# Window attention block in fp32: PSUM banks and steps reordered, turned rows sent whole, second norm in eight operations a unit

## The chip, the cores and the metric

One core of a Trainium2 chip. The metric is the device time of one execution in microseconds (us); lower is better. The core has five engines that run their own instruction queues and meet through semaphores: TensorE (PE, with its weight loads shown as PEld), VectorE (DVE), ScalarE (ACT), GpSimd (POOL) and SyncE (SP), which here issues nearly all DMA transfers.

## What is computed

A Swin-like block on x of shape (4, 256, 256, 96), all fp32. The image is shifted by 4 and cut into windows of 8x8 tokens. With `_ln` a norm over the 96 channels:

```python
h = _ln(win, ln1_g, ln1_b)
q, k, v = h @ wq + bq, h @ wk + bk, h @ wv + bv      # 3 heads of 32
attn = softmax(q k^T / sqrt(32))                     # inside a window of 64 tokens
win = win + (attn v) @ wo + bo
h2 = _ln(win, ln2_g, ln2_b)
win = win + gelu(h2 @ w1 + b1) @ w2 + b2             # 96 -> 384 -> 96
```

## The kernel before, in words

**Units.** A unit is 16 windows (1024 tokens), kept as 8 tiles of 128 tokens by 96 channels in one slot of `stream`. There are 256 units in 16 batches of 16. Every engine runs, per batch, 16 attention steps and then 16 MLP steps. The order of work on each engine is the order of the program text; nothing is scheduled at run time. Engines wait with `wait_ge` on a semaphore; `wait_apart` (L229) is a wait of its own followed by a count.

**Attention step u** is a pipeline over three units: back = u, middle = u + 1, front = u + 2. PE (L690): `scores` of the middle, three `transpose_probs` and later `attend` and two `project_out` of the back, and `project_qk` (four parts) and `project_v` (two parts) of the front between them. ACT (L828): copies the transposed probabilities, the four q/k parts, the attended values `oT` and the two halves of v out of PSUM, makes the exponentials, copies the rounded upper part of the next normed unit (`copy_hT_upper`, L781), and in some steps makes the first norm of a unit of the next batch (`normalise1`, L770, eight operations). DVE (L1088): per head maximum and shift of the middle's scores, then three sums, their reciprocal, two additions of the projected output into `stream` (`add_attention`), the statistics of the second norm (eight operations) and, in 9 of the 16 steps, one more piece of work: the statistics of a loaded unit after steps 2 to 4, or a 32x32-block transpose (`turn_h1`, `turn_h2`) after steps 5, 8, 9, 10, 11 and 13. POOL (L521): scales the probabilities (three operations), subtracts the upper part to get the lower one (`copy_hT_lower`), and finishes the statistics of the norms.

**Eight PSUM banks** (L149 to L157) are shared between these products, and each product waits for whoever reads its bank last. The second half of the projected output lies in bank 6, where the first half of v lies too, so `project_out(u, 1)` waits for ACT's copy of that half (L680).

**MLP step j.** PE (L752): `up` of a unit in two halves of three banks, `down` in two halves. ACT (L913): the GELUs of the second half of unit j, the upper copy of the turned unit j + 2, the GELUs of the first half of unit j + 1, and `normalise1` of a unit of the next batch. DVE (L1161): second norm of unit j + 3 (`normalise2`, then `scale2`, each one operation over 128x768), its turn, the turn of a first norm, statistics, the lower part of unit j + 2, and two additions (`add_mlp`). POOL adds the bias b2 and makes the other half of the lower part.

**Turned rows.** To get channels onto partitions, DVE transposes 32x32 blocks in SBUF, SP sends the result to DRAM and fetches it back with the axes exchanged. The second norm is sent as three transfers (`send_turned`, L278) and fetched as one in 4 KB pieces (`fetch_turned`, L285); the first norm is sent as one (`send_h1`, L296) and fetched as three (`fetch_h1`, L303). In the MLP stage SP's order per unit is: send, store the finished unit (two transfers for a left half row, six for a right one), `send_h1`, fetch (L323 to L329).

## Time and profile before

| | us |
|---|---|
| median of 3 runs | 5499.32 (5499.07 to 5499.84) |
| the profiled execution, its own time | 5499.27 |
| its span in the trace | 5495.1 |
| busy: PE, PEld | 4849.6 (88%), 4009.3 (73%) |
| busy: DVE, ACT, POOL | 4037.0 (73%), 3956.6 (72%), 3805.3 (69%) |
| DMA: busy share of the 16 engines | 38% |

The table is an average over two stages that alternate 16 times. No engine is full, so the time is set by who waits for whom; the shares alone don't tell it. A batch in the middle takes some 339 us: about 183 us of attention and 155 us of MLP.

### The profile page before, as it was taken

Reading aid. Unit: us, or ns where it says so; the run is one execution under the profiler, and the core shown is the slowest. Engines: PE = TensorE matmul, PEld = TensorE weight load, DVE = VectorE, ACT = ScalarE, POOL = GpSimd, SP = SyncE. Lnnn points to the kernel's source line nnn. Section 1 sums busy time; section 2 is a strip of 40 time slices with the busy share of each in tenths; the row PEclk is TensorE's granted clock in tenths of the full one; section 3 lists DMA queues with packets and bytes.
Section 4 is the critical chain, followed back from the end, with each engine's and each line's share of the span. In section 5 each row is a group of like instructions: output and inputs, shape, how many; then the busy total and the mean of one; then the engine's idle time right before and its main releaser. Section 6 shows DMA issues by size and latency. Waiting matters only on the chain.

```text
span 5495.1 us, 291417 instructions
## 1 busy us (share of the span) xinstructions
PE 4849.6 (88%) x109308; PEld 4009.3 (73%) x109308; DVE 4037.0 (73%) x9010; ACT 3956.6 (72%) x8309; POOL 3805.3 (69%) x4329
## 2 busy tenths in 40 slices
PE   6898889899898888988989888898988989888888
PEld 4777777777777777777777777777777777777777
DVE  7868768687686876868767687776877768677686
ACT  6877667686676767768677686776867677676776
POOL 6767757677575876757767577675776757767576
PEclk9999999999999999999999999999999999999999
DMA  4353433434334243343433434234342343523334
GB/s 122 112 149 95 121 104 96 145 90 122 104 99 139 89 131 102 104 132 93 133 93 112 127 92 141 87 111 126 91 144 88 114 121 89 151 88 115 112 93 148
DMA packets 443044, 622.24 MB, mean 113 GB/s; under 512 B 46009, under 2 KB 352538, under 8 KB 442586
## 3 DMA queue, kind: packets, MB, share of 16 engines
q1 hardware_dynamic: 441024, 617.92, 37.9%
q14 instruction: 449, 3.68, 0.2%
q10 hardware_dynamic: 1562, 0.50, 0.0%
q8 instruction: 9, 0.15, 0.0%
HBM read 309.96 MB, written 308.28 MB: 113 GB/s over the span
## 4 chain that ended last, share of the span: by engine, by line
PE 23%; DVE 20%; issue 17%; ACT 17%; DMA 9%; SPq 6%; POOL 5%; ACTq 2%; DVEq 1%; POOLq 0%
PE psum L732 8%; DVE row_max L1012 5%; DMA turned_rows<-probs 4%; PE psum L684 4%; ACT hT_upper L788 4%; DVE stats L958 3%; SPq L276 3%; PE psum L718 3%; DMA oT<-turned_rows 3%; PE psum L655 3%; POOL rstd L425 2%; DVE probs L1019 2%; DVE normed L1055 2%; PE psum L608 2%; PE psum L641 2%
## 5 line engine op out<-in xcount | busy, mean ns | idle before, releaser
L385 POOL TENSOR_TENSOR probs<-probs,prob_inv 128x512 f32<-128x512 f32 x771 | 782.7, 1044 | 1042.0 <-DVE prob_inv L1035 1042.0
L1041 DVE TENSOR_TENSOR stream<-stream,psum 128x384 f32 (+1 forms) x1024 | 551.3, 549 | 783.9 <-PE psum L684 484.8
L777 ACT ACTIVATE normed<-stream,shift,rstd 128x96 f32 (+1 forms) x2176 | 809.4, 462 | 76.5 <-POOL shift L434 43.0
L806 ACT ACTIVATE gelu_odd<-psum 128x512 f32<-128x512 f32 x768 | 403.5, 597 | 553.5 <-PE psum L655 553.4
L425 POOL TENSOR_TENSOR rstd<-variance,minus_half 128x16 f32<-128x16 f32 (+2 forms) x249 | 781.5, 3138 | 20.2
L684 PE MATMUL psum<-wo_w,oT 128*64 128x96 f32 x8192 | 460.4, 256 | 337.4 <-ACT v L811 337.2
L958 DVE BATCH_NORM_STATS2 stats<-stream 128x6 f32 (+2 forms) x4224 | 716.8, 243 | 42.2 <-DVE stream L1041 20.4
L684 PEld LDWEIGHTS psum<-wo_w,oT 128*64 128x64 f32 x8192 | 362.6, 139 | 422.7 <-ACT v L811 385.5
L732 PE MATMUL psum<-w_w,gelu_odd 128*64 128x96 f32 x12288 | 566.9, 255 | 112.8 <-ACT gelu_odd L860 112.7
L732 PEld LDWEIGHTS psum<-w_w,gelu_odd 128*64 128x64 f32 x12288 | 543.1, 143 | 162.7 <-issue 162.7
L732 PEld LDWEIGHTS psum<-w_w,gelu_even 128*64 128x64 f32 x12288 | 535.6, 142 | 125.5 <-issue 125.5
L732 PE MATMUL psum<-w_w,gelu_even 128*64 128x96 f32 x12288 | 559.4, 253 | 74.9 <-ACT gelu_even L860 74.4
L1019 DVE TENSOR_TENSOR probs<-psum,row_max 128x512 f32<-128x512 f32 x771 | 533.0, 691 | 26.6
L1012 DVE TENSOR_REDUCE row_max<-psum 128x8 f32<-128x512 f32 x771 | 520.6, 675 | 16.4 <-PE psum L641 16.4
L1027 DVE TENSOR_REDUCE prob_sum<-probs 128x8 f32<-128x512 f32 x771 | 488.5, 677 | 44.7 <-ACT probs L817 41.6
L817 ACT ACTIVATE probs<-probs 128x512 f32<-128x512 f32 x771 | 470.2, 625 | 65.5 <-DVE probs L1019 61.6
L482 POOL TENSOR_TENSOR stream<-stream,b_all 128x768 f32 (+1 forms) x256 | 498.2, 1949 | 18.9 <-POOL rstd L425 13.8
L860 ACT ACTIVATE gelu_odd<-psum 128x512 f32<-128x512 f32 x768 | 407.2, 587 | 94.8 <-PE psum L718 86.6
L608 PE MATMUL psum<-hT_upper,qk_split_upper 128*96 128x512 f32 x1032 | 448.2, 434 | 22.3 <-POOL hT_lower L393 22.3
L475 POOL TENSOR_TENSOR h2T_odd_lower<-oT,h2T_odd_upper 96x512 fp32r<-96x512 f32 x112 | 146.1, 1305 | 434.8 <-ACT h2T_odd_upper L869 434.8
L860 ACT ACTIVATE gelu_even<-psum 128x512 f32<-128x512 f32 x768 | 406.2, 588 | 37.4 <-PE psum L718 28.0
L608 PE MATMUL psum<-hT_lower,qk_split_upper 128*96 128x512 f32 x1032 | 409.2, 397 | 0.0
(99 smaller groups left out, 11078.6 us busy)
## 6 DMA issues: line engine op xcount, KB each, us to landing
turned_rows<-probs SPq DMA_DIRECT2D x624, 128.0 KB
turned_rows<-probs SPq DMA_DIRECT2D x208, 384.0 KB, 2.8
stream<-in_x SPq DMA_DIRECT2D x272, 192.0 KB, 3.1
h_raw_even<-turned_rows SPq DMA_DIRECT2D x390, 128.0 KB
h_raw_odd<-turned_rows SPq DMA_DIRECT2D x387, 128.0 KB
out<-stream SPq DMA_DIRECT2D x256, 192.0 KB
stream<-in_x SPq DMA_DIRECT2D x272, 180.0 KB
out<-stream SPq DMA_DIRECT2D x256, 180.0 KB
```

The costliest lines, as they stand in the source:

```text
L385: nc.gpsimd.tensor_tensor(block_h, block_h, inv, ALU.mult).then_inc(probs_ready, 1)
L425: nc.gpsimd.tensor_tensor(flat(rstd), variance[:, 0:n], minus_half[:, 0:n], ALU.pow)\
L482: nc.gpsimd.tensor_tensor(now, now, b2_all[:, :].unsqueeze(1).to_broadcast((P, TILES, C)), ALU.add).then_inc(b2_added, 1)
L608: last = nc.tensor.matmul(psum[0:C, QK_BANKS[n], :], qk_split[w][:, which, :], hT_split[h][:, group * SHARES:(group + 1) * SHARES], start= ...
L684: last = nc.tensor.matmul(psum[WT * side:WT * (side + 1), O_BANKS[g], t * C:(t + 1) * C], oT[:, c * P + WT * side:c * P + WT * (side + 1)] ...
L732: last = nc.tensor.matmul(psum[WT * side:WT * (side + 1), DOWN_BANKS[part], t * C:(t + 1) * C], gelu[parity][:, j, c * P + WT * side:c * P ...
L777: last = nc.scalar.activation(normed1[:, t, :], stream[:, slot, t * C:(t + 1) * C], ACT.Identity, bias=shift1[:, index, t:t + 1], scale=rs ...
L860: nc.scalar.activation(in_rows[:, 2 * part:2 * part + 2, :, :], psum[:, UP_BANKS[part][j], :].rearrange("p (b t i) -> p b t i", b=2, i=BLOCK),
L958: last = nc.vector.bn_stats(stats[:, index, c, :], stream[:, slot, c * C:(c + 1) * C])
L1012: nc.vector.tensor_reduce(row_max[:, h, :], psum[:, S_BANKS[h], :].rearrange("p (t k) -> p t k", k=WT), AXIS.X, ALU.max).then_inc(max_step, 1)
L1019: nc.vector.tensor_tensor(probs[:, buffer, h, :, :], psum[:, S_BANKS[h], :].rearrange("p (t k) -> p t k", k=WT), row_max[:, h, :].unsqueez ...
L1041: nc.vector.tensor_tensor(part, part, psum[:, banks[g], 0:GROUP], ALU.add).then_inc(added, 1)
```

## The change

PSUM banks move: v to (5, 6), the projected output to (2, 3), and the waits with them. ACT makes the first exponential ahead of the q/k copies, and splits the upper copy: its first half goes ahead of the second pair of q/k copies, its second half behind the copies of v. POOL makes its first lower half ahead of the probabilities. In the MLP, ACT puts the copy of the turned unit between two halves of `normalise1`, behind both groups of GELUs; DVE makes the lower part between the two additions and the second norm in eight operations with two per-partition scalars each; SP fetches a turned unit ahead of the last three stores and of `send_h1`. Turned rows travel as one transfer each way, for which the channels are held in another order and the rows of the weights are exchanged alike on the host. The diff, cut to its core:

```diff
-        turned_dram = nc.dram_tensor("turned_rows", (RING, CBLOCKS, BLOCK, TBLOCKS, RUN), ...
+        turned_dram = nc.dram_tensor("turned_rows", (RING, P, SEG), ...
...
-        V_BANKS = (6, 5)
-        O_BANKS = (3, 6)
+        V_BANKS = (5, 6)
+        O_BANKS = (2, 3)
...
+            def channel_major(rows):
+                return rows.rearrange("(t c) (b x) -> (c b) t x", c=BLOCK, b=CBLOCKS)
...
-                for cb in range(CBLOCKS):
-                    sp.dma_start(turned_dram[place, cb].rearrange("c t x -> t c x"),
-                                 source[:, RUN * cb:RUN * (cb + 1)]).then_inc(h2_left, 16)
+                sp.dma_start(turned_dram[place], source).then_inc(h2_left, 16)
...
-                sp.dma_start(raw, turned_dram[place].rearrange("b c t x -> (b c) (t x)"))\
+                sp.dma_start(raw.rearrange("q (t x) -> q t x", t=TBLOCKS), channel_major(turned_dram[place]))\
...
-                sp.dma_start(turned1_dram[slot].rearrange("b p x -> p b x"),
-                             source.rearrange("p (b x) -> p b x", b=CBLOCKS)).then_inc(h1_left, 16)
+                sp.dma_start(turned1_dram[slot], source).then_inc(h1_left, 16)
...
-                for cb in range(CBLOCKS):
-                    sp.dma_start(h_raw[parity][BLOCK * cb:BLOCK * (cb + 1), :].rearrange("c (t x) -> c t x", t=TBLOCKS),
-                                 turned1_dram[slot, cb].rearrange("(t c) x -> c t x", c=BLOCK))\
-                        .then_inc(h1_back[parity], 16)
+                sp.dma_start(h_raw[parity][0:C, :].rearrange("q (t x) -> q t x", t=TBLOCKS),
+                             channel_major(turned1_dram[slot])).then_inc(h1_back[parity], 16)
...
-                    store(batch_row + i // 2, i % 2)
+                    store(batch_row + i // 2, i % 2, slice(0, 3))
+                    fetch_late(batch + i + 4, n)
+                    if i % 2:
+                        store(batch_row + i // 2, 1, slice(3, 6))
                     if i >= 2:
                         send_h1(batch + BATCH + i + 1, turned1_late)
-                    fetch_late(batch + i + 4, n)
...
+                    copy_hT_lower(batch + s + 3, (s + 3) % 2, 0)
                     normalise_probs(batch + s + 1, (s + 1) % 2)
-                    copy_hT_lower(batch + s + 3, (s + 3) % 2)
+                    copy_hT_lower(batch + s + 3, (s + 3) % 2, 1)
...
                     if g == 0:
+                        need(shift_done, HEADS * (u - 1) + 2)
+                    else:
                         need(oT_copied, 2 * (u - 1))
-                    else:
-                        need(shift_done, HEADS * (u - 1) + 2)
...
-                need(v_copied, 2 * (u + 1))
+                need(v_copied, 2 * u + 1)
...
                 if h == 0:
-                    pe.wait_ge(qk_copied, 4 * (u + 1) + 2)
+                    wait_apart(pe, qk_copied, 4 * (u + 1) + 2)
+                    pe.wait_ge(attn_added, 2 * u + 1)
                 elif h == 1:
                     pe.wait_ge(qk_copied, 4 * (u + 1) + 3)
                 else:
-                    pe.wait_ge(attn_added, 2 * u + 1)
+                    pe.wait_ge(attn_added, 2 * u + 2)
...
                 wait_apart(pe, pt_copied, HEADS * (u + 1))
-                wait_apart(pe, attn_added, 2 * u + 2)
+                wait_apart(pe, v_copied, 2 * (u + 2))
...
                 if g == 0:
+                    wait_apart(pe, qk_copied, 4 * (u + 2) + 2)
                     pe.wait_ge(oT_copied, 2 * (u + 1))
-                else:
-                    pe.wait_ge(v_copied, 2 * (u + 2) + 1)
...
+                if not absent(middle):
+                    exps(middle, 1 - half, 0)
                 if not absent(front):
                     copy_qk(front, 0)
                     copy_qk(front, 1)
                 if not absent(middle):
-                    exps(middle, 1 - half, 0)
+                    exps(middle, 1 - half, 1)
                 if not absent(back):
                     copy_oT(back, 0)
                     copy_oT(back, 1)
                 if not absent(middle):
-                    exps(middle, 1 - half, 1)
                     exps(middle, 1 - half, 2)
+                copy_hT_upper(u + 3, 1 - half, 0)
                 if not absent(front):
                     copy_qk(front, 2)
                     copy_qk(front, 3)
-                copy_hT_upper(u + 3, 1 - half)
-                if not absent(front):
                     copy_v(front, half, 0)
                     copy_v(front, half, 1)
+                copy_hT_upper(u + 3, 1 - half, 1)
...
-                def mlp_step(j, odd):
+                def mlp_step(j, odd, norm):
                     gelus(batch + j, odd, 1)
+                    gelus(batch + j + 1, 1 - odd, 0)
+                    if norm:
+                        normalise1(batch + BATCH + j + 1, j + 1, range(TILES // 2))
                     copy_h2T_upper(batch + j + 2, odd)
-                    gelus(batch + j + 1, 1 - odd, 0)
+                    if norm:
+                        normalise1(batch + BATCH + j + 1, j + 1, range(TILES // 2, TILES))
...
-                nc.vector.tensor_tensor(normed2[:, :, :],
-                                        stream[:, slot_of(u), :].rearrange("p (t c) -> p t c", c=C),
-                                        mean2[:, index, :].unsqueeze(2).to_broadcast((P, TILES, C)),
-                                        ALU.subtract).then_inc(centre2_step, 1)
-
-            def scale2(b, u, index):
-                dve.wait_ge(centre2_step, (BATCH - AHEAD) * b + index - AHEAD + 1)
-                nc.vector.tensor_tensor(normed2[:, :, :], normed2[:, :, :],
-                                        rstd2[:, index, :].unsqueeze(2).to_broadcast((P, TILES, C)),
-                                        ALU.mult).then_inc(ln2_ready, 1)
+                for t in range(TILES):
+                    last = nc.vector.tensor_scalar(
+                        normed2[:, t, :], stream[:, slot_of(u), t * C:(t + 1) * C],
+                        mean2[:, index, t:t + 1], rstd2[:, index, t:t + 1], ALU.subtract, ALU.mult)
+                last.then_inc(ln2_ready, 1)
...
                     statistics1(batch + BATCH + AHEAD + j, AHEAD + j, batch_row + BATCH_ROWS + row, half)
+                    add_mlp(batch + j, 0)
                     copy_h2T_lower(b, j + 2, parity)
-                    add_mlp(batch + j)
+                    add_mlp(batch + j, 1)
```

## Rows read from the trace of the kernel before

**Rows 1.** Windows: stretch, length, busy (count) of PE PEld DVE ACT POOL; granted clock; DMA.

```profile
2466.70:2610.90 144.20, 129.72 (x4058) 103.62 (x4056) 119.27 (x290) 114.84 (x232) 112.88 (x131) 1.00 0.32 94
2622.00:2777.10 155.10, 140.95 (x1827) 120.78 (x1828) 103.69 (x211) 103.69 (x230) 106.23 (x121) 0.97 0.46 138
```

**Rows 2.** Waits: engine, line, waited for; us in total, times, longest.

```profile
POOL probs L385 <- DVE prob_inv L1035: 1042.0, 256, 24.9
...
ACT h2T_odd_upper L869 <- DMA oT<-turned_rows: 366.1, 107, 7.6
PE psum L684 <- ACT v L811: 337.2, 255, 6.0
...
ACT h2T_even_upper L869 <- DMA h_raw_odd<-turned_rows: 209.5, 81, 4.8
```

**Rows 3.** Timeline of PE, one attention step: start, length, what, idle before.

```profile
2533.05 0.88 PE L684 MATMUL psum<-wo_w,oT 128*64 128x96 f32 x16 [0.76 <-ACT v L811]
2533.93 1.28 PE L641 MATMUL psum<-kT,qT 32*64 32x64 f32 x96
2535.14 1.53 PE L655 MATMUL psum<-ident,probs 128*128 128x128 f32 x12
...
2543.76 0.88 PE L684 MATMUL psum<-wo_w,oT 128*64 128x96 f32 x16 [0.76 <-ACT v L811]
2544.57 1.28 PE L641 MATMUL psum<-kT,qT 32*64 32x64 f32 x96
```

**Rows 4.** Timeline of ACT in the same step.

```profile
2535.84 1.57 ACT L806 ACTIVATE gelu_odd<-psum 128x512 f32<-128x512 f32 x3 [2.46 <-PE psum L655]
...
2542.18 1.15 ACT L788 ACTIVATE hT_upper<-h_raw_odd 96x512 fp32r<-96x512 f32 x2
2543.22 0.87 ACT L811 ACTIVATE v<-psum 128x384 f32<-128x384 f32 x2
2543.96 2.98 ACT L777 ACTIVATE normed<-stream,shift,rstd 128x96 f32 x8
```

**Rows 5.** Timeline of DVE in the same step.

```profile
2534.08 0.56 DVE L1041 TENSOR_TENSOR stream<-stream,psum 128x384 f32 x1 [1.01 <-PE psum L684]
2534.79 1.38 DVE L958 BATCH_NORM_STATS2 stats<-stream 128x6 f32 x8 [0.15 <-DVE stream L1041]
2536.08 0.67 DVE L1012 TENSOR_REDUCE row_max<-psum 128x8 f32<-128x512 f32 x1
2536.79 0.69 DVE L1019 TENSOR_TENSOR probs<-psum,row_max 128x512 f32<-128x512 f32 x1
```

**Rows 6.** Groups of DVE: count, busy us, mean ns of one, idle before.

```profile
L1055 DVE TENSOR_TENSOR normed<-stream,mean 128x768 f32 (+1 forms) x208 | 305.8, 1470 | 28.3 <-issue 23.4
...
L1062 DVE TENSOR_TENSOR normed<-normed,rstd 128x768 f32<-128x768 f32 x208 | 275.0, 1322 | 18.5
...
L1072 DVE STREAM_TRANSPOSE probs<-normed 128x768 f32<-128x768 f32 x208 | 203.5, 978 | 113.2 <-DMA turned_rows<-probs 84.8 <-DVE normed L1062 28.4
...
L976 DVE TENSOR_SCALAR gelu_even<-gelu_odd,ln_cols 96x384 f32<-96x384 f32 x1 | 0.4, 406 | 0.0
```

**Rows 7.** Timeline of DVE and POOL in an MLP step.

```profile
2687.21 2.58 DVE L1062 TENSOR_TENSOR normed<-normed,rstd 128x768 f32<-128x768 f32 x1
...
2687.13 1.85 POOL L482 TENSOR_TENSOR stream<-stream,b_all 128x768 f32 x1
```

**Rows 8.** Timeline of SP's issues, one unit of the MLP stage.

```profile
2691.12 1.78 SPq L282 DMA_DIRECT2D turned_rows<-probs  x3
2693.45 4.28 SPq L276 DMA_DIRECT2D out<-stream  x6
...
2698.89 0.32 SPq L288 DMA_DIRECT2D oT<-turned_rows  x1
```

**Rows 9.** DMA issues: count, KB each, median us to landing.

```profile
turned_rows<-probs SPq DMA_DIRECT2D x208, 384.0 KB, 2.8
...
oT<-turned_rows SPq DMA_DIRECT2D x112, 384.0 KB, 3.6
```

More of the change, by code:

```diff
@@ L768, in absent, with normalise1, copy_hT_upper @@
                 return isinstance(u, int) and u < 0
[L770 to L774 removed]
+            def normalise1(u, index, tiles=range(TILES)):
+                if tiles[0] == 0:
+                    wait_apart(act, rstd1_ready, u + 1)
+                    if not (isinstance(u, int) and u == 0):
+                        wait_apart(act, h1_turned, u)
                 slot = u % SLOTS if isinstance(u, int) else u & (SLOTS - 1)
[L776 removed]
+                for t in tiles:
                     last = nc.scalar.activation(normed1[:, t, :], stream[:, slot, t * C:(t + 1) * C], ACT.Identity,
                                                 bias=shift1[:, index, t:t + 1], scale=rstd1[:, index, t:t + 1])
[L779 to L789 removed]
+                if tiles[-1] == TILES - 1:
+                    last.then_inc(ln1_ready, 1)
+            def copy_hT_upper(u, parity, g):
+                if g == 0:
+                    wait_apart(act, h1_back[parity], 8 * (u - parity) + 16)
+                if not (isinstance(u, int) and u == 0):
+                    act.wait_ge(qk_done, 4 * (u - 1) + 2 * g + 2)
+                tokens = slice(g * SHARES, (g + 1) * SHARES)
+                nc.scalar.activation(hT_split[0][0:C, tokens], h_raw[parity][0:C, tokens], ACT.Copy)\
+                    .then_inc(hT_upper_copied, 1)
             def copy_qk(u, n):
@@ L1205 @@
     for name in _INS:
-        a = np.ascontiguousarray(inputs[name])
+        a = np.asarray(inputs[name])
+        if name in _CHANNEL_ROWS:
+            a = np.swapaxes(a.reshape(CBLOCKS, BLOCK, -1), 0, 1).reshape(a.shape)
+        a = np.ascontiguousarray(a)
         arrays[f"in_{name}"] = a
```

77 lines of the change are left out of this document (31 added, 46 removed).

## The prediction

> **What bounds the kernel now.** I read the windows of the two stages first [rows 1]. They show no engine full in either: thirteen attention steps of a batch take 144.20 us with PE busy for 129.72, so PE, the fullest, idles for 14.48. The MLP stage takes 155.10 with PE busy for 140.95, idle for 14.15, and there its granted clock is 0.97 of full. If that shortfall is all spent at the lower level (1.2 of 2.4 GHz), 6% of the stretch, 9.3 us, ran at half speed and cost 4.65. If PE never waited, a batch would be 14.48 + 14.15 + 4.65 = 33.3 us shorter. That is the ceiling.
>
> The waits then say who PE waits for [rows 2]. In attention it is one wait in each of 255 steps: the second half of the projected output waits for ACT's copy of v, 337.2 us in all. In the MLP, ACT's copies of the turned unit wait for the fetch, 366.1 us in 107 units and 209.5 in 81, or 3.4 and 2.6 us each; the GELUs behind them on ACT are what PE then lacks. POOL is no bound of attention: it waits 1042.0 us for DVE's reciprocals, 4.1 us in each of 256 steps.
>
> The timelines of one step show why the wait is there. From one second half of the output to the next are 10.71 us (2533.05 to 2543.76), 0.76 of it waiting; PE's own work is thus 9.95 [rows 3]. A loop through ACT closes at the same length: from that half to the scores 0.88, to the transposes 1.21, 0.70 until ACT starts its copies (L806, at 2535.84), 7.38 in which ACT works without a pause until its copy of v (2543.22), and 0.54 until PE goes on [rows 3, 4]. The sum is 10.71. ACT's order and the bank of v set the step.
>
> **Attention, part by part.** The output's halves move to banks 2 and 3, so neither waits for v any more. The scores wait instead for the first copy of v (bank 5), with everything that PE does in the step queued behind. This takes the 0.88 out of the loop. ACT's upper copy is split, and its second half, half of 1.15, goes behind v [rows 4]. The loop becomes 10.71 - 0.88 - 0.57 = 9.26, below PE's 9.95: a plain step goes to 9.95.
>
> But the first exponential now stands ahead of the q/k copies. ACT is ready for it at 2535.84 + 1.57 = 2537.41; DVE's shift ends at 2536.79 + 0.69 = 2537.48 [rows 4, 5]. So there is no slack: whatever DVE does between two steps goes into the loop at full length. After steps 2 to 4 these are eight statistics, 1.38 [rows 5], and the loop is some 10.7. After six other steps it is a turn, 0.98 [rows 6], and the loop is some 10.3. After steps 8, 10 and 12 ACT also has `normalise1`, 2.98 [rows 4]; its work per step is 2543.96 - 2535.84 = 8.12, with the norm 11.1, so it is 1.15 late and the loop some 10.4 (a DVE turn falls under this delay where both meet). The thirteen steps of the window thus give three plain ones at 9.95, three at 10.7, four at 10.3 and three at 10.4, together 134.4 instead of 144.2: 9.8 us less in a batch.
>
> The other edits here I cost at nothing. PE's new waits (the first transposition and the third for DVE's additions, the output for the second q/k copy, the values' product for the older v) each come after work that is done earlier. The third has the least cover: DVE's second addition ends 1.59 after the output half starts (2534.64 against 2533.05), the transposition starts 0.88 + 1.21 + some 0.9 (two thirds of the row of transposes, whose end overlaps) after it, 2.99; the cover is 1.4 us [rows 3, 5]. POOL's halves move by one product each, inside its 4.1 us of waiting. ACT's wait for the fetched unit now has the second q/k copies and v queued behind; this matters at the 15 starts of a batch, where PE already waits up to 6.0 us on the same path [rows 2]. The loop is shorter by 1.4 there and these copies are longer by about as much, so I take zero. One fetch instead of three saves SP issues that nobody waits for.
>
> **MLP, part by part.** In the unit shown, SP issues the send at 2691.12 in three pieces (1.78), six stores (4.28), `send_h1`, and only at 2698.89 the fetch, 7.77 later [rows 8]. After the change the send is one issue (0.32, as the row of the fetch), half of the stores (2.14) lie inside its landing of 2.8 [rows 8, 9], and the fetch leaves some 3.5 us after the send started: 4.3 earlier. In a unit with two stores it is about 2 earlier. `send_h1`, now behind the fetch and the last three stores, leaves at about 3.5 + 0.3 + 2.2 = 6.0, no later than before. The fetch reads pieces of 1 KB where it read 4 KB. No row shows this; the bounds are the 2.8 of a send in 1 KB pieces and twice the 3.6 of the fetch. I take 3.6, as its bytes and partitions are the same [rows 9].
>
> The second norm was two operations of 1.470 and 1.322 us [rows 6], 2.79. The eight new ones have no row. The cheap end is a quarter of the 384-column operation of their kind, 0.10 each, 0.8 in all [rows 6]; the dear end is ACT's eight of the same shape with two per-partition operands, 2.98 [rows 4]. I take 1.38, the eight 96-column operations on DVE [rows 5]: 1.4 saved. They are off PE's path except through the turned unit, so this counts there only.
>
> Together a turned unit is back 3.4 to 5.7 us earlier. ACT also asks for it later, behind another group of GELUs and half of a norm (1.5). The mean waits of 3.4 and 2.6 go, and the longest, 7.6, nearly [rows 2]. ACT's half norm ahead of the copy is covered: ACT is busy for 103.69 of 155.10 in this stage, as is DVE [rows 1]. Then PE is the bound, at 155.10 - 18.8 = 136.3. I keep 2.8 for the starts and ends of the stage: 16 us less in a batch.
>
> **Sum.** 9.8 + 16 = 25.8 a batch; times 16 is 413. The span of 5495.1 becomes 5082; with the 4.2 us around it the execution comes to 5086. The profiled execution is within 0.1 us of the median, so I say 5090.
>
> **The rivals.** *PE never waits.* DVE's pieces between the steps would have to fit; the loop's lack of slack speaks against it. 16 x 33.3 = 533 less: 4966. Chance 0.12.
>
> *The wait only moves.* The scores wait for the same copy of v, and if DVE or POOL delay ACT by another 0.7 us per step, attention stays at 144 and only the MLP gains: 5499 - 256 = 5243. For it speaks that DVE and ACT are busy for 119 and 115 of 144 and both in series [rows 1]; against it, that the loop's arithmetic closed to 0.01. Chance 0.17.
>
> *POOL shuts the eight operations out.* One row shows the second norm operation at 2.58 against its mean of 1.32, begun 0.08 after POOL's addition of 1.85 [rows 6, 7]: it ended 0.81 after POOL's (2689.79 against 2688.98). Eight operations can be held anew each. With two such holds a unit's norm is 1.38 + 2 x 1.85 = 5.1; DVE's 103.69 / 16 = 6.5 a step [rows 1] becomes 6.5 - 2.8 + 5.1 = 8.8, over PE's 136.3 / 16 = 8.5, and with its own waits for PE about 9.0: the MLP gains 8, not 16. A fetch at its dear end of 7.2 gives about the same. 16 x (9.8 + 8) = 285 less: 5214. Chance 0.12. The Trainium skill bears on this in SBUF — State Buffer, Who interferes with whom: VectorE and GpSimd share a pair of SBUF ports as a lock for a whole instruction, for two SBUF inputs as for a tensor-scalar operation in its two-port mode. By that rule the holds stay as they were for the two operations and can only grow in number; the row agrees with the lock, and none here shows it for the new form.
>
> *Slower: the transposes wait for DVE.* The third one (L653) now waits for the second addition. If DVE ends it over 1.4 us later than in the row, PE stands for the rest. To undo 25.8 us in 16 steps it must be 3.0 late in every step; at 4 late, 2.6 x 256 = 666 more, less 413: about 5752. DVE's idle in the thirteen steps, 24.9 us or 1.9 each [rows 1], speaks against it. Chance 0.06. That gains and new waits cancel has 0.03.
>
> **How the numbers follow.** The forecast, 5090, keeps 0.50. Its own bounds are 5000 (the pieces on DVE hide by half, the MLP at 136.3) and 5180 (attention gains 6, the MLP 14). The range takes in the first three rivals but for their outer edges: 4960 to 5280. A measurement here tells 0.2%, 11 us, from no change. Faster: 0.50 + 0.12 + 0.17 + 0.12 = 0.91; same 0.03; slower 0.06.
>
> **What would show it.** Right: the row of waits for v at the output gone; plain steps at 9.95 and those after statistics near 10.7; ACT's waits for the fetch below 1 us a unit; MLP stretches near 139 with the clock at 1.00; eight norm operations in about 1.4. Wrong: the same 11.1 a step with the scores waiting for ACT (the second rival); MLP steps at 9 with DVE in the chain (the third); PE waiting at the transposes for DVE's addition (the fourth).

## The result and the profile after

The changed kernel takes 5355.76 us, median of 4 runs (5352.56 to 5361.70); the kernel before, run beside it on the same chip, 5499.58. The ratio is 0.974 (95% interval 0.9729 to 0.9752): 144 us faster, where 409 were forecast and the range ended at 5280. The profiled execution has a span of 5356.1.

The windows of the two stages are read first, with the columns of [rows 1], for the same batch: thirteen attention steps, then the MLP stage.

```profile
2405.24:2542.36 137.12, 130.87 (x4059) 102.70 (x4057) 119.48 (x292) 111.59 (x231) 112.34 (x132) 1.00 0.34 99
2552.97:2705.57 152.60, 140.20 (x1824) 118.21 (x1825) 111.96 (x290) 106.42 (x230) 97.89 (x121) 0.98 0.43 142
```

The attention steps went from 144.20 to 137.12, 7.1 of the 9.8 us forecast. The MLP went from 155.10 to 152.60, 2.5 of 16, and its granted clock is still below full. Added over all 16 batches (from the scores of the first full step on; each stage taken from its first product to the next stage's first, the last one to the end of the span), attention lost 92.5 us, from 2939.3 to 2846.8, and the MLP 47.8, from 2497.4 to 2449.6.

The waits of after, with the columns of [rows 2], say what became of what was to go.

```profile
POOL hT_lower L391 <- ACT hT_upper L791: 964.1, 238, 28.9
...
ACT normed L779 <- POOL shift L432: 326.7, 86, 6.0
...
ACT normed L779 <- DVE probs L1011: 185.1, 95, 3.2
...
PE psum L719 <- DVE h2T_even_lower L1080: 136.8, 80, 3.8
...
ACT h2T_odd_upper L873 <- DMA oT<-turned_rows: 0.4, 2, 0.2
```

PE's wait for v at the projected output (337.2 in [rows 2]) is gone (its scores now wait 146.0 us for v, some 106 of it at the starts of batches), and so are ACT's waits for the fetch of the turned unit: 366.1 and 209.5 became 0.4. In their place stands `normalise1` on ACT (L779): it waits 326.7 us for POOL's `shift`, the last operation of a first norm's statistics, and 185.1 for DVE's turn `probs`, which frees the buffer that `normalise1` writes. PE feels it in the fourth line: 136.8 us of waiting for the lower part that DVE makes from ACT's late copy. POOL too waits no longer for DVE's reciprocals but for ACT's upper half; attention's 4 us of idle on POOL only moved to the operation that now comes first in its order.

One step of the MLP as the timeline shows it, ACT first, then POOL and PE; the columns are start, length, what, idle before:

```profile
2610.01 1.14 ACT L873 ACTIVATE h2T_odd_upper<-oT 96x512 fp32r<-96x512 f32 x2
...
2618.53 1.54 ACT L779 ACTIVATE normed<-stream,shift,rstd 128x96 f32 x4 [3.07 <-POOL shift L432]
2619.98 1.14 ACT L873 ACTIVATE h2T_even_upper<-h_raw_odd 96x512 fp32r<-96x512 f32 x2
...
2611.32 1.29 POOL L473 TENSOR_TENSOR h2T_odd_lower<-oT,h2T_odd_upper 96x512 fp32r<-96x512 f32 x1 [6.99 <-ACT h2T_odd_upper L873]
2612.58 0.23 POOL L404 TENSOR_TENSOR mean_gap<-stats 128x16 f32<-128x16 f32 x1
...
2614.71 2.91 POOL L423 TENSOR_TENSOR rstd<-variance,minus_half 128x16 f32<-128x16 f32 x1
2617.77 0.22 POOL L432 TENSOR_TENSOR shift<-minus_mean,rstd 128x16 f32<-128x16 f32 x1
...
2614.15 4.18 PE L733 MATMUL psum<-w_w,gelu_even 128*64 128x96 f32 x96 [0.26 <-ACT gelu_even L864]
...
2624.12 1.12 PE L733 MATMUL psum<-w_w,gelu_odd 128*64 128x96 f32 x21 [0.24 <-ACT gelu_odd L864]
```

These rows close a loop, a chain of waits that ends where it began. From ACT's copy to POOL's lower half is 1.31 (2610.01 to 2611.32); to the statistics 1.26; to `shift` 5.19; to ACT's half norm 0.76; to the next copy, behind that half norm, 1.45. The sum is 9.97, and from `down` to `down` on PE is 9.97 too (2614.15 to 2624.12). POOL can't begin its statistics before its lower half, that half needs ACT's copy, and the copy now stands behind a norm that needs the statistics.

POOL makes these statistics for two units at a time. In the step before, ACT's norm waits for DVE instead; the rows of ACT and DVE there, up to the copy at 2610.01:

```profile
2599.95 1.13 ACT L873 ACTIVATE h2T_even_upper<-h_raw_odd 96x512 fp32r<-96x512 f32 x2
...
2608.56 1.54 ACT L779 ACTIVATE normed<-stream,shift,rstd 128x96 f32 x4 [3.08 <-DVE probs L1011]
...
2600.60 0.69 DVE L1080 TENSOR_TENSOR h2T_even_lower<-h_raw_odd,h2T_even_upper 96x512 fp32r<-96x512 f32 x1 [2.62 <-ACT h2T_even_upper L873]
2601.21 0.54 DVE L1047 TENSOR_TENSOR stream<-stream,psum 128x384 f32 x1
2601.87 4.21 DVE L1062 TENSOR_SCALAR normed<-stream,mean,rstd 128x96 f32 x8
2606.33 0.98 DVE L1073 STREAM_TRANSPOSE probs<-normed 128x768 f32<-128x768 f32 x1 [0.24 <-DVE normed L1062]
2607.23 0.94 DVE L1011 STREAM_TRANSPOSE probs<-normed 128x768 f32<-128x768 f32 x1
```

This is a second loop through the same half norm: copy, DVE's lower part, an addition, the eight operations, two turns, half norm, next copy, 10.06 from copy to copy, with 4.21 of it the eight operations.

From `down` to `down` on PE, the distance is 8.41 in the first four steps of the batch, which is what PE needs; over the whole batch it is 8.41 four times, then 11.82, 9.37, 9.97, 8.41, 13.56, 9.18, 9.98, 10.08, 9.96, 8.41 and 7.21.

The eight operations as a group of DVE, with the columns of [rows 6]:

```profile
L1062 DVE TENSOR_SCALAR normed<-stream,mean,rstd 128x96 f32 (+1 forms) x1664 | 717.1, 501 | 19.5 <-issue 12.2 <-POOLq L441 4.4
```

And in the timeline a second unit of them on DVE, then what POOL does beside the first, that of 2601.87:

```profile
2612.12 2.29 DVE L1062 TENSOR_SCALAR normed<-stream,mean,rstd 128x96 f32 x8 [0.31 <-issue]
...
2601.26 1.29 POOL L473 TENSOR_TENSOR h2T_even_lower<-h_raw_odd,h2T_even_upper 96x512 fp32r<-96x512 f32 x1 [1.40 <-ACT h2T_even_upper L873]
2602.51 1.83 POOL L480 TENSOR_TENSOR stream<-stream,b_all 128x768 f32 x1
```

717.1 us over 208 units are 3.45 a unit, where 1.38 was taken and the two operations had 2.79 [rows 6]. Beside POOL's two long operations eight take 4.21; beside the small ones of the statistics (from 2612.58) 2.29; the shortest of all units is 1.99.

### The profile page after: what moved, and what is told of

It is laid out like the page before. It is cut to its first block, busy times and chain, and to the rows that moved or that the text cites. A ratio compares the mean times of both kernels' runs of the same rounds, so it can differ in the third digit from the quotient of the medians.

```text
span 5356.1 us, 292993 instructions
## 1 busy us (share of the span) xinstructions
PE 4868.4 (91%) x109308; PEld 3957.0 (74%) x109308; DVE 4139.9 (77%) x10258; ACT 3941.3 (74%) x8309; POOL 3642.9 (68%) x4329
## 4 chain that ended last, share of the span: by engine, by line
PE 30%; POOL 21%; issue 18%; ACT 10%; DVE 9%; DMA 4%; ACTq 2%; DVEq 2%; SPq 2%; POOLq 1%
POOL rstd L423 9%; PE psum L609 7%; PE psum L733 5%; POOL probs L384 4%; PE psum L719 4%; PE psum L626 4%; PE psum L657 3%; DMA h_raw_odd<-turned_rows 3%; PE psum L685 3%; PE psum L672 3%; ACT normed L779 3%; DVE normed L1062 2%; DVE stream L1047 2%; DVE stats L964 2%; ACTq L779 2%
## 5 line engine op out<-in xcount | busy, mean ns | idle before, releaser
L779 ACT ACTIVATE normed<-stream,shift,rstd 128x96 f32 (+1 forms) x2176 | 828.1, 459 | 519.9 <-POOL shift L432 326.7
L391 POOL TENSOR_TENSOR hT_lower<-h_raw_odd,hT_upper 96x512 fp32r<-96x512 f32 x258 | 329.2, 1276 | 676.8 <-ACT hT_upper L791 672.9
L809 ACT ACTIVATE gelu_odd<-psum 128x512 f32<-128x512 f32 x768 | 423.0, 597 | 439.6 <-PE psum L657 432.9
L1062 DVE TENSOR_SCALAR normed<-stream,mean,rstd 128x96 f32 (+1 forms) x1664 | 717.1, 501 | 19.5 <-issue 12.2
L733 PEld LDWEIGHTS psum<-w_w,gelu_even 128*64 128x64 f32 x12288 | 511.3, 137 | 59.5 <-issue 59.5
L733 PE MATMUL psum<-w_w,gelu_even 128*64 128x96 f32 x12288 | 535.2, 247 | 11.0 <-ACT gelu_even L864 10.8
L391 POOL TENSOR_TENSOR hT_lower<-h_raw_even,hT_upper 96x512 fp32r<-96x512 f32 x260 | 332.5, 1279 | 292.1 <-ACT hT_upper L791 291.2
L657 PE MATMUL psum<-ident,probs 128*128 128x128 f32 x3072 | 473.7, 292 | 62.7 <-POOL probs L384 41.0
L864 ACT ACTIVATE gelu_odd<-psum 128x512 f32<-128x512 f32 x768 | 421.8, 589 | 100.7 <-PE psum L719 78.7
L642 PE MATMUL psum<-kT,qT 32*64 32x64 f32 x24672 | 345.8, 230 | 161.6 <-ACT v L814 146.0
L480 POOL TENSOR_TENSOR stream<-stream,b_all 128x768 f32 (+1 forms) x256 | 470.3, 1839 | 21.3 <-POOL rstd L423 13.8
```

The lines of the kernel that those rows point to most:

```text
L391: nc.gpsimd.tensor_tensor(lower[:, tokens], h_raw[parity][0:C, tokens], upper[:, tokens], ALU.subtract).then_inc(hT_copied, 1)
L657: last = nc.tensor.transpose(psum[:, PT_BANKS[h], quad * P:(quad + 1) * P], probs[:, buffer, h, 2 * quad:2 * quad + 2, :].rearrange("p a k ...
L733: last = nc.tensor.matmul(psum[WT * side:WT * (side + 1), DOWN_BANKS[part], t * C:(t + 1) * C], gelu[parity][:, j, c * P + WT * side:c * P ...
L779: last = nc.scalar.activation(normed1[:, t, :], stream[:, slot, t * C:(t + 1) * C], ACT.Identity, bias=shift1[:, index, t:t + 1], scale=rs ...
L1062: last = nc.vector.tensor_scalar(normed2[:, t, :], stream[:, slot_of(u), t * C:(t + 1) * C], mean2[:, index, t:t + 1], rstd2[:, index, t:t ...
```

## The experiments

The theory: in the MLP the new order on ACT puts the waits of `normalise1` ahead of the copy of the turned unit, and the loops that this closes took the gain. The rivals: the eight operations are held by POOL and set the pace; or the fetch, the banks or the early exponential didn't give what they were counted for. Each kernel is the changed one with the edit shown, unless it says otherwise; ratios are to the kernel before, run beside it.

**The copy ahead of the whole norm.**

```diff
                     gelus(batch + j + 1, 1 - odd, 0)
-                    if norm:
-                        normalise1(batch + BATCH + j + 1, j + 1, range(TILES // 2))
                     copy_h2T_upper(batch + j + 2, odd)
                     if norm:
-                        normalise1(batch + BATCH + j + 1, j + 1, range(TILES // 2, TILES))
+                        normalise1(batch + BATCH + j + 1, j + 1)
```

> The changed kernel with one edit: in ACT's MLP step the copy of the turned unit stands ahead of all of the first norm instead of behind its first half. Theory A: in the changed kernel the first norm's waits (for POOL's statistics 326.7 us, for DVE's turn 185.1 us) stand ahead of the copy, and this is what holds the MLP at 152.6 us a batch. Then the stage falls to about 140 us and the time to some 5155 us (16 x 12.5 less than 5356). Theory B: the eight operations of the second norm, 3.45 us a unit, hold DVE and with it the stage. Then the time stays within 30 us of 5356. Theory C: the fetch in 1 KB pieces comes late. Then ACT's copies wait for the fetch by about what they no longer wait for the norm, and the time stays within 30 us too.

5178.29 us, 0.9412 (0.9395 to 0.9429): 178 us less than the changed kernel. The window of the same MLP stage and two rows of ACT's timeline in it:

```profile
2476.62:2618.24 141.62, 137.15 (x1825) 118.19 (x1825) 113.73 (x290) 108.98 (x230) 101.11 (x121) 0.99 0.46 153
...
2526.84 1.15 ACT L873 ACTIVATE h2T_odd_upper<-oT 96x512 fp32r<-96x512 f32 x2
2529.90 2.98 ACT L779 ACTIVATE normed<-stream,shift,rstd 128x96 f32 x8 [1.91 <-DVE probs L1009]
```

The norm still waits, but the copy is through before it. The MLP over 16 batches falls by 176 us, from 2449.6 to 2273.6, which is all of the difference. PE's wait for DVE's even lower part falls from 136.8 to 6.0 us, so its new place between the two additions, which this edit leaves alone, is not the cause. The theory is shown, by an edit that moves one group of instructions past another and doesn't touch DVE's eight operations (676.6 us in this run).

**The second norm in two operations again**, in the changed kernel and with the copy first. The edit is the removed half of the diff at `normalise2` and `scale2`.

> The changed kernel with the second norm on DVE back in two operations over the whole unit. Theory A: DVE's norm is one link of the loop that runs through ACT's copies once in two steps, so 0.5 to 0.7 us a unit is worth about half of that a step: some 4 us a batch, 5290 us. Theory B: DVE is the bound of the MLP; the stage falls to about 140 us and the time to some 5160 us.

> The kernel with the copy first (5178 us), with the second norm on DVE in two operations. In the changed kernel these two cost 154 us where a loop of two steps ran through them. Theory: with the copy first that loop is gone, so the form of the norm is worth little: within 40 us of 5178. Rival: DVE's norm holds the MLP by itself (through the turn and POOL's blocked operations); then the time rises by over 100 us.

5509.93, ratio 1.0014 (1.0004 to 1.0023), and 5268.34, 0.9567 (0.9551 to 0.9583). Both theories of the first run forecast a gain, and it lost; the second run lies between its two. The form is worth 154 and 90 us, although DVE is busy no longer with the two operations than with the eight: (407.6 + 227.7) / 208 = 3.05 us a unit in the first of these. So what the form gives lies elsewhere. ACT's wait for POOL's `shift` is 466.9 us where the changed kernel has 326.7, and 218.2 where the copy-first one has 128.4.

**The early exponential and the banks, each undone.** The first puts `exps(middle, 1 - half, 0)` behind `copy_qk(front, 1)` again. The second, with the copy first, takes the banks of v and of the output and PE's waits from the kernel before.

> The changed kernel with ACT's first exponential behind the first pair of q/k copies again, as it stood before. Theory A: ahead of these copies it waits for DVE's first shift, at full length in the 9 steps that follow an extra piece on DVE; behind them 1.1 us of the wait is covered, so these steps go from about 10.6 to 10.0 and the time falls by some 70 us, to 5285. Rival: what DVE does later (the sums need all exponentials) then closes the loop, or the copies were not ready in time, and the time stays within 15 us of 5356 or rises.

5380.89, 0.9793 (0.9767 to 0.9820). That is 25 us more than the changed kernel, but the early exponential is worth less. Of the 21 us between the two profiled executions only 6.6 lie in attention; 12.5 lie in the MLP, where this run has three batches at 156.4 to 156.8 us instead of 152.7, which the edit doesn't explain. Plain steps go from 9.85 to 9.99 up to 10.20 to 10.23, two of the three steps after statistics from 10.53 to 10.37, and the step after the first turn stays at 10.62: it pays where DVE is early and costs where DVE is late.

> The kernel with the copy first (5178 us), with the banks of v and of the output and PE's waits for them as before (6, 5 and 3, 6). Theory: the second half of the output and the scores are in ACT's loop again, 0.88 us longer: steps of 9.88 go to about 10.1 to 10.2, those of 10.5 to about 11.4, some 9 us a batch and 5320 us in all. Rival: ACT's order (first exponential and upper copy) is what shortened the step; then the time stays within 30 us of 5178.

5251.78, 0.9537 (0.9521 to 0.9553): 73 us more than with the copy first, and all of it in attention (2915.7 against 2841.8). With the old banks but the other edits, PE's wait for v at the output is down to 155.1 us in 63 steps from the 337.2 of [rows 2]: the other edits had taken away about half of that wait. The loss is about half of the 142 us that the theory of this run forecast.

**The old MLP, and the transfers alone.** The first has all orders of the MLP and the two operations as before, with the new attention and the single transfers. The second is the kernel before with nothing but the single transfers and the order of channels that they need.

> The changed kernel with all orders of the MLP stage as before (second norm in two operations, SP's, ACT's and DVE's orders), only the attention changes and the single transfers kept. If the MLP's orders are worth the 3 us a batch that the two traces show, the time is about 5356 + 48 = 5404. If the single transfers alone shorten the MLP's round trip (the send's landing now 2.3 us and one issue instead of three), the stage is at 150 or below and the time at 5320 or below, which would say that the new orders cost time.

> The kernel before with single transfers and the channels in their order, and no other edit. Theory (three pieces a send cost SP 1.78 of issue and 0.5 of landing, on a path where ACT waited 3.4 and 2.6 us a unit for the fetch): MLP from 155.5 to about 149 a batch, attention as before at 183, 5395. Rival (the transfers were hidden, and what the MLP gained with the old orders came from elsewhere): 5480 or more.

5281.65, 0.9601 (0.9584 to 0.9618), and 5417.85, 0.9845 (0.9829 to 0.9862). With them the change comes apart into three: transfers alone 1 to 0.9845, 85 us less; attention's orders and banks on top, 0.9845 to 0.9601, 134 less; the MLP's orders and the eight operations on top of that, 0.9601 to 0.974, 76 **more**. And since the same without the eight operations is 1.0014, the reordered MLP alone costs some 227 and the eight give 151 of it back. The transfers were the whole gain of the MLP: 2497.4 to 2375.7 with them alone. They also cost 38.9 in attention (2939.3 to 2978.2), at the starts of batches, whose first two steps take 17.83 and 12.33 instead of 16.01 and 11.67. The MLP's new orders do gain once the copy is first: 2273.6.

Why the transfers are worth so much stands in SP's waits, before and then with the changed kernel, and in SP's issues for one unit before:

```profile
SPq L234 <- DMA turned_rows<-probs: 239.7, 118, 4.5
...
SPq L233 <- DMA turned_rows<-probs: 29.9, 22, 2.0
```

```profile
2699.39 1.81 SPq L282 DMA_DIRECT2D turned_rows<-probs  x3
2701.76 1.79 SPq L276 DMA_DIRECT2D out<-stream  x2
2703.95 1.04 SPq L300 DMA_DIRECT2D turned_rows<-probs  x1
2707.20 0.33 SPq L288 DMA_DIRECT2D h_raw_odd<-turned_rows  x1
```

SP is through with its other issues at 2704.99 and stands until 2707.20 for the landing of the three pieces, 7.7 us after the first was issued. By the trace's semaphore events the three pieces land 6.7 us after the first issue (median of 255), the single transfer of the same 384 KB 2.3. The pieces also lay otherwise in DRAM; number and layout weren't tried apart. From a send's first issue to its fetch are 7.13 us after a left half row and 8.02 after a right one before (medians over the MLP stages), 3.83 and 6.19 with the transfers alone, 3.04 and 3.21 in the changed kernel.

**SP's order undone**, with the copy first:

```diff
-                    store(batch_row + i // 2, i % 2, slice(0, 3))
-                    fetch_late(batch + i + 4, n)
-                    if i % 2:
-                        store(batch_row + i // 2, 1, slice(3, 6))
+                    store(batch_row + i // 2, i % 2)
                     if i >= 2:
                         send_h1(batch + BATCH + i + 1, turned1_late)
+                    fetch_late(batch + i + 4, n)
```

> The kernel with the copy first (5178 us), with SP's order of the MLP as before: all stores and the send of the first norm ahead of the fetch. The prediction counted up to 4.3 us a unit of earlier fetch here as what frees the MLP. If that holds, ACT's copies wait for the fetch again by 1 to 3 us in every second unit and the MLP goes from 141.6 to some 148 us, the time to about 5280. If the single transfers and the later place of the copy on ACT are enough, the time stays within 25 us of 5178.

5162.24, 0.9374 (0.9358 to 0.9390), 16 us less than with the fetch ahead. Its fetches leave 3.81 and 6.19 us after the send, as with the transfers alone, against 3.04 and 3.21. With the copy first, the part of the earlier fetch that SP's order brings is worth nothing.

**The start of a batch.** The rows of SP and ACT there, in the kernel before and then in the changed one:

```profile
2772.24 9.57 SPq L276 DMA_DIRECT2D out<-stream  x8
2786.35 1.37 SPq L310 DMA_DIRECT2D h_raw_odd<-turned_rows  x3
...
2790.08 1.15 ACT L788 ACTIVATE hT_upper<-h_raw_odd 96x512 fp32r<-96x512 f32 x2 [4.62 <-DMA h_raw_odd<-turned_rows]
```

```profile
2700.71 9.52 SPq L275 DMA_DIRECT2D out<-stream  x8
2716.65 0.35 SPq L308 DMA_DIRECT2D h_raw_odd<-turned_rows  x1
...
2720.55 0.63 ACT L791 ACTIVATE hT_upper<-h_raw_odd 96x512 fp32r<-96x512 f32 x1 [7.80 <-DMA h_raw_odd<-turned_rows]
```

SP issues the fetch only after the last stores have landed and its own loop has turned. From the last issue of a store to the fetch are 4.54 us before (2781.81 to 2786.35) and 6.42 after. By SP's instructions in the trace the stores land 1.2 us after their last issue in both, and the loop's turn takes some 2.5 in both; the changed kernel has 2.0 more at the head of the loop, where no wait is seen to end. ACT waits 7.80 instead of 4.62, with q, k and v queued behind it. The first step of a batch (scores to scores, median) went from 16.01 to 17.36. In this experiment, with the copy first, SP fetches that unit ahead of the last stores, and no longer in step 0:

```diff
+                    if i == BATCH - 2:
+                        for ready in h2T_ready:
+                            wait_apart(sp, ready, batch + BATCH - 1)
+                        fetch_h1(batch + BATCH + 3, 1)
                     store(batch_row + i // 2, i % 2)
```

> The kernel with the copy first (5178 us) with one more edit: SP fetches the unit that the first attention step of a batch needs while the last stores of the batch before are still to be issued, instead of behind the wait for all stores and the loop's end. Theory: the 17.5 us of a batch's first step (16.0 before the change) are ACT's wait for this fetch, and the change made it longer because the second q/k copies and those of v now stand behind it. Then the first step falls to about 11 us and the time by 15 x 6.5 = 100 us, to some 5080. Rival: the start of a batch is held by something else (table load, loop ends of the engines, the clock); then the first step stays above 15 us and the time within 20 us of 5178.

5041.95, 0.9153 (0.9138 to 0.9168): 136 us less, all in attention (2841.8 to 2706.9). The rows at the same place show the fetch ahead of the eight stores, and ACT goes on without a pause; the first step is 9.86, where the theory took 11:

```profile
2552.95 0.36 SPq L308 DMA_DIRECT2D h_raw_odd<-turned_rows  x1
2553.86 8.63 SPq L275 DMA_DIRECT2D out<-stream  x8
...
2564.82 0.65 ACT L796 ACTIVATE hT_upper<-h_raw_odd 96x512 fp32r<-96x512 f32 x1
```

**Shorter statistics on POOL.** To the last kernel SP's old MLP order; then, on top, POOL finishing the second norm's statistics for two units at a time (`if j in (2, 4, 6, 8)`, `finish2(call, batch + at, at, 2)`) instead of four; then the two operations in that one.

> Copy first, the next batch's first unit fetched early, and SP's MLP order of before. The fetch order was worth -16 us with the copy first (5162 against 5178), the early fetch -136. If the two are separate: 5042 - 16 = 5026, MLP 140.3 a batch, attention 167.5. Rival: the stores of before's order now stand between the fetch of a unit and the early fetch at the batch's end, and give back the 16: 5042 or a little more.

> As the one above, and POOL finishes the second norm's statistics for two units at a time after steps 2, 4, 6 and 8, where it finished four after steps 2 and 6. Theory (the MLP stalls that are left stand behind POOL's long finishes: steps 4, 5 and 8 to 10 are over the 8.41 of a free step): MLP from 140.3 to 136 or 137 a batch, some 55 us less in all, 4970. Rival (they stand behind DVE's turns and POOL's own additions, so that two more calls of POOL cost what the split saves): within 20 us of the one above.

> As the one above with the second norm in two operations over 128x768. Theory (the form counts because the long operations make POOL's finishes late, which a shorter finish forgives): within 40 us of the split one. Rival (the long operations delay POOL's additions and lower halves as much, or DVE's own turn): still the 90 us that they cost with the copy first.

5044.56, 0.9166 (0.9150 to 0.9181): no different from the one without SP's old order, as its rival said. 4997.67, 0.908 (0.9065 to 0.9095): 47 us less, and this MLP stage at last runs nearly at PE's pace, at a granted clock of 1.00:

```profile
2399.09:2536.82 137.73, 135.19 (x1824) 116.61 (x1825) 110.48 (x290) 107.48 (x230) 106.47 (x139) 1.00 0.48 160
```

It is the fastest kernel of this study, 505 us under the 5503.00 of the kernel before in the same runs. The third is 5159.37, 0.9378 (0.9362 to 0.9394): the two operations still cost 162 us. The theory that a shorter finish forgives them falls. POOL, DVE and ACT in one MLP step of that run:

```profile
2526.41 0.95 POOL L408 TENSOR_TENSOR mean_gap<-stats 128x16 f32<-128x16 f32 x1
2527.32 0.23 POOL L409 TENSOR_TENSOR spread<-stats 128x16 f32<-128x16 f32 x1
...
2532.09 0.99 POOL L436 TENSOR_TENSOR shift<-minus_mean,rstd 128x16 f32<-128x16 f32 x1
...
2525.43 1.84 DVE L1070 TENSOR_TENSOR normed<-normed,rstd 128x768 f32<-128x768 f32 x1
...
2532.04 0.95 DVE L1063 TENSOR_TENSOR normed<-stream,mean 128x768 f32 x1
...
2533.61 2.98 ACT L783 ACTIVATE normed<-stream,shift,rstd 128x96 f32 x8 [5.58 <-POOL shift L436]
```

`mean_gap` and `shift` are 0.23 and 0.22 in the rows of the changed kernel above, the first of them beside the eight short operations (at 2612.58, between 2612.12 and 2614.41). Here each is drawn out to 0.95 and 0.99: `mean_gap` ends at 2527.36, 0.09 behind DVE's multiplication, and `shift` at 2533.08, 0.09 behind DVE's subtraction. DVE's whole-unit operation keeps POOL out until it ends, and these two begin and end the finish that ACT's norm waits for.

**What the form acts through.** Four kernels: the norm on four of eight tiles; b2 added to one tile of eight, which takes 1.4 us a step from POOL, with the eight and with the two operations; and the two long operations cut into sixteen.

> The changed kernel with DVE's second norm on four of the eight tiles (the other four keep what the buffer held). The eight operations took 3.45 us a unit, so some 1.7 go in 208 units. Theory A (in the changed kernel the MLP stands behind POOL's statistics; the length of DVE's norm is no term of its own): 0 to 60 us less than the changed kernel, 5300 to 5356. Rival (the norm's length lies on the path of the turned unit, as the prediction counted it): 208 x 1.7 = 350 less, near 5000.

> The changed kernel with POOL's addition of b2 on one of the eight tiles, so that POOL has some 1.6 us less to do in each MLP step (the other seven tiles lack b2). If POOL's lateness is what ACT's first norm waits for (326.7 us in 86 waits), the MLP goes from 152.6 to some 145 a batch: 5230. If DVE's turn and the order on ACT alone hold it, within 30 us of 5356.

> As the one above with the norm in two operations over 128x768, which cost 154 us with the whole addition of b2 and 162 with split statistics. Theory (two long operations cost only because they make a full POOL late): with 1.6 us of slack on POOL in each step, at most 50 us over the one above. Rival (they cost by themselves, on DVE or in the turned unit's path): still 120 or more over it.

> The changed kernel with the norm as eight subtractions and eight multiplications of one tile each, the two long operations in eight pieces. Theory (what counts is how long one DVE instruction keeps POOL out): POOL gets in between the pieces, 5350 to 5420, though DVE works some 1 us a unit longer. Rival (two-input operations keep POOL out whatever their length, or their sum counts): 5510 or more.

The half norm has 5286.45, 0.9609 (0.9593 to 0.9626). DVE saves 717.1 - 496.4 = 220.7 us and the kernel 69, much nearer to theory A than to the rival, a little outside its 60: some 0.3 of the norm's length counts, and it shows in ACT's wait for DVE's turn, 105.9 instead of 185.1. That fits the second loop above, which holds the eight operations and closes only in the steps where ACT waits for that turn.

The smaller b2 has 5221.66, 0.9491 (0.9475 to 0.9508), 134 us less, as forecast to 8 us: with POOL earlier, ACT waits less, 272.6 us for `shift` and 109.3 for the turn instead of 326.7 and 185.1. With the two operations it has 5366.22, 0.9757 (0.9739 to 0.9775), 145 more: a POOL with room to spare doesn't forgive them either, and the theory of a full POOL falls too. In all four pairs ACT waits longer for `shift`, and POOL is busy longer with the same work:

| pair | two less eight operations, us | ACT's wait for `shift`, eight and two | ACT's wait for the turn, eight and two | POOL busy, eight and two |
|---|---|---|---|---|
| changed kernel | 154 | 326.7, 466.9 | 185.1, 187.8 | 3642.9, 3782.8 |
| copy first | 90 | 128.4, 218.2 | 118.4, 29.0 | 3695.6, 3827.5 |
| split statistics | 162 | 120.8, 306.5 | 8.3, 3.7 | 3785.3, 3952.6 |
| small b2 | 145 | 272.6, 409.5 | 109.3, 124.7 | 3284.1, 3462.7 |

In the changed kernel and with the small b2, the longer wait for `shift` (140 and 137 us) is about the cost. In the other two that sum doesn't close. With the copy first ACT waits as much less for the turn as it waits more for `shift`, and its GELUs wait 73 us longer for PE instead; with the split statistics 186 more stand beside 102 less for the fetch. Common to all four is POOL, drawn out by 132 to 179 us (in the changed kernel `mean_gap` goes from 65.7 to 124.4 us in all, while `shift` stays at 33.3). By which wait that reaches PE differs from pair to pair, and for the copy first it stays open.

The sixteen pieces have 5504.18, 1.0007 (0.9997 to 1.0016), close to the number of the rival; the lines give another reason for it. The waits of that run:

```profile
ACT normed L780 <- POOL shift L433: 311.6, 82, 4.9
ACT normed L780 <- DVE probs L1012: 301.7, 96, 4.5
```

The wait for `shift` is that of the eight operations again (326.7), not of the two (466.9): POOL did get in between the pieces, as the theory had it (it is busy for 3666.8 us, 24 more than with the eight, where the two had 140 more). But sixteen pieces keep DVE busy for (621.0 + 353.3) / 208 = 4.68 us a unit, its turn comes later, and the wait for that went from 185.1 to 301.7, while the GELUs of even units wait 144.7 us for PE instead of 55.7. The time alone would have been read as the rival. That these two waits make the cost is read from the lines; no other run tests it.

## Why the prediction was wrong

**The step that failed** is the sentence "ACT's half norm ahead of the copy is covered: ACT is busy for 103.69 of 155.10 in this stage, as is DVE". It priced the half norm at its work, 1.5 us, and covered that with ACT's idle time. What was moved ahead of the copy is also all that `normalise1` waits for. The prediction said nothing of who is queued behind these waits, though POOL's `shift` and DVE's turn of a first norm feed it in the kernel before as well. The idle share of an engine covers work; it doesn't cover a wait in front of something that the waited-for engine itself needs. The runs showed two loops in its place, of 9.97 through POOL's statistics and 10.06 through DVE's turn, against PE's 8.41 a step. This cost 178 us, shown by the copy moved ahead.

**The second norm** was mis-sized: 1.38 was taken for the eight operations, 1.99 is the shortest and 3.45 the mean, so that nothing was saved on DVE. The rival "POOL shuts the eight operations out" saw the holds, 5.1 us a unit by its estimate. It missed their place: only some 0.3 of the length counts. And the sign is turned round: with the eight DVE keeps POOL out less, and they are worth 90 to 162 us. The prediction weighed the Trainium skill, SBUF — State Buffer, Who interferes with whom, by DVE's side alone. Its lock for a whole instruction agrees with the rows above from the other side as well: POOL's 0.23 became 0.95 beside DVE's 1.84.

**The fetch.** "4.3 earlier" was the larger half of the MLP's gain. The waits for the fetch did go, to 0.4 us, but the old order of SP takes no longer (5162 against 5178). The fetch does leave as much earlier as forecast (8.02 to 3.21 us after the send), but the single transfer brings 3.3 us of that after a left half row and 1.8 after a right one, and the rest, which SP's order brings, was worth nothing. The prediction counted the send's landing as 2.8, from the row in [rows 9]; that row is the first norm's, one transfer already. The three pieces of the second norm took 6.7.

**PE as the bound at 136.3** was right as a floor; the fastest kernel, with the copy first and the statistics split, comes within 1.4 us of it: 137.73 at a clock of 1.00.

**Attention** held by its mechanism. A plain step was forecast at 9.95 and is 9.85 to 9.99; a step after statistics was forecast at 10.7 and is 10.53 to 10.63. The three rows that make the latter, DVE and then ACT:

```profile
2416.03 2.66 DVE L964 BATCH_NORM_STATS2 stats<-stream 128x6 f32 x16 [0.15 <-DVE stream L1047]
...
2419.31 0.69 DVE L1025 TENSOR_TENSOR probs<-psum,row_max 128x512 f32<-128x512 f32 x1
...
2420.03 0.63 ACT L820 ACTIVATE probs<-probs 128x512 f32<-128x512 f32 x1 [1.24 <-DVE probs L1025]
```

ACT stands before the first exponential until DVE's shift is through, as the prediction said ("there is no slack"). The steps after a turn and those with a first norm were sized too small: 10.3 and 10.4 were taken, most are 10.5 to 10.9 and one in the window is 11.80, in which the scores wait 1.5 us for ACT's copy of v. That is the 2.7 us missing from the thirteen steps. Of the start of a batch "I take zero" was 1.35 too low for the first step and 0.69 for the second (11.67 to 12.36). Together these are most of what lies between the 157 forecast and the 92.5 that came.

The second rival, that the wait only moves, named attention. There it came about only at the starts of batches and in one step of the window; it mattered in the MLP, which the rival took as safe. Left open: why SP takes 2.0 us longer at the head of its loop (the kernel with the transfers alone has 6.0 from the last store's issue to the fetch, too), and which of DVE's and ACT's pieces makes the steps after a turn long. Neither was tried.

## What to carry to other kernels

Before an instruction is moved ahead of another, write down what it waits for and who feeds that, and follow each feeder back: when one of them needs the work that is now behind, the waits close a loop, and the idle share of the engines says nothing of it. An operation that keeps another engine out is priced by what it does to that engine's next instruction on the path, not only by its own time; the lines to look at are the other engine's busy time and who waits for it. And a transfer that must be there first after a turn of the outer loop goes ahead of the stores: here that was worth as much as all of attention's orders together.

## What the runs showed of the hardware that was not expected

A POOL operation of 0.23 us became 0.95 beside one whole-unit operation of DVE. The same two operations in sixteen pieces let it in: POOL's busy time in the changed kernel was 3782.8 us with the two, 3666.8 with the sixteen and 3642.9 with the eight of the other kind. So the length of a single instruction set how late POOL was here, while the sum set how late DVE itself was (3.05 us a unit for two, 4.68 for sixteen, 3.45 for eight). The held side can be DVE as well: eight operations took 4.21 beside two long POOL operations and 2.29 beside its small ones.

A send of 384 KB landed in 2.3 us as one transfer in pieces of 3 KB, in 2.8 as one transfer in pieces of 1 KB ([rows 9], the first norm), and 6.7 us after the first issue as three transfers of 128 KB in pieces of 1 KB. The trace has 16 semaphore events for each single send and 5 for each of the three, so more than their number differs; what made them slow wasn't tried apart. The fetch into `oT` landed in 3.4 us in pieces of 1 KB in the changed kernel, in 3.6 with the transfers alone, and in 3.6 in pieces of 4 KB before ([rows 9]): the finer pieces cost nothing that shows.
